# A two-layer graph network: the stores of three stages move from ScalarE's queue to SyncE's

## What was changed

ScalarE issues no store any more. SyncE issues each behind the loads of the same step, with a fixed lag after the load of the newest group: `table0` 11 steps, `x1_dram` 7, `table1` 9, `out` 8. Each store still waits for the same semaphores; as SyncE works in order, a load that stands after a store waits for that store's data too. Sizes, layouts, buffers and all computation stay.

```diff
@@ -556,8 +556,15 @@
 
                     need(sp, S[f"x_in{slot}"], 16 * r)
                     sp.dma_start(xb[:, eighth(u, 0), :, :], rows4(x, g)).then_inc(S[f"x_in{slot}"], 16)
-
-            rounds(sp, load_nodes, 0)
+                g = grp(i, u, 11)
+                if g:
+                    g, slot, r = g
+
+                    sp.wait_ge(S["n_evac"], g + 1)
+                    sp.wait_ge(S["n_col"], g + 1)
+                    sp.dma_start(runs4(table0, g), flat(ya[:, slot, :, :])).then_inc(S[f"t0_out{slot}"], 16)
+
+            rounds(sp, load_nodes, 11)
 
 
             for k in range(4):
@@ -587,10 +594,22 @@
 
                     need(sp, S["x1_rdy"], n - 3)
                     sp.dma_start(xb[:, slot, :, :], rows4(x, n)).then_inc(S[f"xl_in{slot}"], 16)
+                n = grp(i, u, 7)
+                if n:
+                    n, slot, r = n
+
+                    sp.wait_ge(S["x1_rdy"], n + 1)
+                    sp.dma_start(runs4(x1_dram, n), flat(x1[:, slot, :, :])).then_inc(S[f"x1_out{slot}"], 16)
+                n = grp(i, u, 9)
+                if n:
+                    n, slot, r = n
+
+                    sp.wait_ge(S["t1_rdy"], n + 1)
+                    sp.dma_start(runs4(table1, n), flat(h[:, slot, :, :])).then_inc(S[f"t1_out{slot}"], 16)
 
 
             sp.wait_ge(S["n_h"], GROUPS)
-            rounds(sp, load_layer0, 4)
+            rounds(sp, load_layer0, 9)
 
 
             for k in range(4):
@@ -609,10 +628,19 @@
 
                     need(sp, S[f"xx_in{slot}"], 16 * r)
                     sp.dma_start(flat(xb[:, eighth(u, 0), :, :]), runs4(x1_dram, g)).then_inc(S[f"xx_in{slot}"], 16)
+                n = grp(i, u, 8)
+                if n:
+                    n, slot, r = n
+
+                    sp.wait_ge(S["o_y"], n + 1)
+                    sp.dma_start(rows4(out, n), x1[:, slot, :, :]).then_inc(S[f"y_out{slot}"], 16)
 
 
             sp.wait_ge(S["x1_rdy"], GROUPS)
-            rounds(sp, load_layer1, 0)
+            rounds(sp, load_layer1, 8)
+
+            for k in range(4):
+                sp.wait_ge(S[f"y_out{k}"], 16 * LAPS[k])
 
 
         @block.gpsimd
@@ -1262,14 +1290,6 @@
                     act.wait_ge(S["n_tp"], g + 1)
                     need(act, S["n_mm"], g - 1)
                     A(hT[:, slot % 2, :], bank[4 + slot % 2][:, :], ACT.Relu).then_inc(S["n_hT"], 1)
-                g = grp(i, u, 6)
-                if g:
-                    g, slot, r = g
-
-                    act.wait_ge(S["n_evac"], g + 1)
-                    act.wait_ge(S["n_col"], g + 1)
-                    act.dma_start(runs4(table0, g), flat(ya[:, slot, :, :])).then_inc(S[f"t0_out{slot}"], 16)
-
             rounds(act, node_step, 6)
             act.wait_ge(S["deg_sum"], 2)
             A(dsq[:, 1:3, :], deg[:, 1:3, :], ACT.Sqrt).then_inc(S["deg_sqrt"], 1)
@@ -1290,8 +1310,6 @@
                     n, slot, r = n
                     act.wait_ge(S["l_stats"], n + 1)
                     A(sd[:, slot, :], mv[:, slot, :, 1], ACT.Sqrt, bias=eps_t[:, :]).then_inc(S["l_sd"], 1)
-                    act.wait_ge(S["x1_rdy"], n + 1)
-                    act.dma_start(runs4(x1_dram, n), flat(x1[:, slot, :, :])).then_inc(S[f"x1_out{slot}"], 16)
                 g = grp(i, u, 1)
                 if g:
                     g, slot, r = g
@@ -1318,8 +1336,6 @@
                         ins = A(h[:, slot, j, :], x1[:, slot, j, :], ACT.Relu, bias=bi1[:, slot, j:j + 1],
                                 scale=sc1[:, slot, j:j + 1])
                     ins.then_inc(S["t1_rdy"], 1)
-                    act.wait_ge(S["t1_rdy"], n + 1)
-                    act.dma_start(runs4(table1, n), flat(h[:, slot, :, :])).then_inc(S[f"t1_out{slot}"], 16)
 
 
             act.wait_ge(S["tables_rdy"], 2)
@@ -1346,11 +1362,6 @@
                         ins = A(agg[:, slot % 2, j, :], bank[4 + slot % 2][:, j * D:(j + 1) * D], ACT.Copy,
                                 scale=scale_of(2, n, j))
                     ins.then_inc(S["o_agg"], 1)
-                n = grp(i, u, 8)
-                if n:
-                    n, slot, r = n
-                    act.wait_ge(S["o_y"], n + 1)
-                    act.dma_start(rows4(out, n), x1[:, slot, :, :]).then_inc(S[f"y_out{slot}"], 16)
                 n = grp(i, u, 2)
                 if n:
                     n, slot, r = n
@@ -1390,10 +1401,8 @@
                 act.wait_ge(S[f"x1_out{k}"], 16 * LAPS[k])
                 act.wait_ge(S[f"t1_out{k}"], 16 * LAPS[k])
             repeat_first(S["r_in0"], 64)
-            rounds(act, layer1_step, 8)
-
-            for k in range(4):
-                act.wait_ge(S[f"y_out{k}"], 16 * LAPS[k])
+            rounds(act, layer1_step, 6)
+
 
 
 # ---- launch: one core; rows padded to whole tiles, indices and edges laid out by tile ----

```

## What the kernel has to compute

```python
h = relu(layernorm(x))
transf = h @ W_node + b_node
edg = edge_attr @ W_edge + b_edge
norm = rsqrt(deg_src)[src] * rsqrt(deg_dst)[dst]          # degrees + 1
agg = segment_sum(norm * relu(transf[src] + edg), dst)
x = x + relu(agg + relu(transf + root) / deg_dst)         # layer 0
h = relu(layernorm(x))
fh = h * deg_dst ** -0.5                                  # degree at least 1
agg = segment_sum(fh[src], dst) * deg_dst ** -0.5
out = concat(h, agg) @ W + b
x = x + out / norm2(out)                                  # layer 1
```

## Baseline

| | us |
|---|---|
| median of 3 runs | 1392.33 (1387.72 to 1394.73) |
| the profiled execution | 1389.91, its span 1388.1 |
| TensorE / VectorE / ScalarE / GpSimd busy | 1204.0 / 1149.0 / 991.3 / 1029.0 |
| SyncE's queue | 131.12 MB, 31.4% of 16 DMA engines |
| ScalarE's queue | 102.99 MB, 21.2% |
| GpSimd's queue (gathers) | 51.63 MB, 15.0% |

### One profiled run, no edit

One profiled execution on the slowest core, in us unless ns is written; L12 is line 12 of the kernel. 1 busy time (PEld: TensorE's weight loads), 2 busy tenths in 40 slices (PEclk: granted clock), 3 DMA queues, 4 the chain that ended last, 5 costly groups with the idle time before them and its releaser, 6 DMA issues. The chain is left out here.

```text
span 1388.1 us, 35307 instructions
## 1 busy us (share of the span) xinstructions
PE 1204.0 (87%) x8474; PEld 982.9 (71%) x8474; DVE 1149.0 (83%) x4534; ACT 991.3 (71%) x3437; POOL 1029.0 (74%) x1327
## 2 busy tenths in 40 slices
PE   6886999976999898888899871899999999999997
PEld 3434777753766666666677651899888888999987
DVE  8997677785999999999989982589878878888887
ACT  6884777741778888888888872567776767776666
POOL 5776999977777777777777724777777777777770
PEclk9997999986999999999999985899999999999999
DMA  4004999954899999999999964255555555555553
GB/s 131 1 1 136 289 290 284 287 180 138 266 307 317 329 326 324 322 321 309 312 297 312 318 212 136 66 144 157 160 156 144 157 153 148 159 160 144 156 151 108
DMA packets 267869, 288.28 MB, mean 208 GB/s; under 512 B 27228, under 2 KB 179655, under 8 KB 267659
## 3 DMA queue, kind: packets, MB, share of 16 engines
q1 hardware_dynamic: 148490, 131.12, 31.4%
q10 hardware_dynamic: 94080, 102.99, 21.2%
q0 software_dynamic: 25088, 51.63, 15.0%
HBM read 182.66 MB, written 102.96 MB: 206 GB/s over the span
## 5 line engine op out<-in xcount | busy, mean ns | idle before, releaser
L1120 PEld LDWEIGHTS bank<-ring,pick 128*128 128x128 f32 x3344 | 404.0, 195 | 159.3 <-issue 158.5
L621 POOL DMA_INDIRECT ring<-table,src_use x392 | 392.2, 1001 | 155.2 <-issue 148.2
L1120 PE MATMUL bank<-ring,pick 128*128 x3344 | 430.5, 283 | 82.6 <-DMA ring<-table,src_use 33.1
L621 POOL DMA_INDIRECT gath<-table,src_use x392 | 382.4, 976 | 129.0 <-issue 120.5
L876 DVE TENSOR_TENSOR pick<-iota,rel 128x512 f32<-128x512 f32 x209 | 135.0, 690 | 115.4 <-PE bank L1120 108.4
L1346 ACT ACTIVATE agg<-bank,scales 128x128 f32<-128x128 f32 x392 | 112.1, 368 | 159.7 <-PE bank L1120 159.7
L647 POOL TENSOR_SCALAR h<-xb,rs,nb 128x128 f32<-128x128 f32 x392 | 171.5, 450 | 14.7 <-DVE nb L777 14.4
L1286 ACT ACTIVATE q<-ya,scales 128x128 f32<-128x128 f32 x392 | 125.3, 390 | 73.1 <-DVE scales L910 62.4
L1318 ACT ACTIVATE h<-x,bi,sc 128x128 f32<-128x128 f32 x392 | 161.3, 493 | 0.6 <-ACT h L1318 0.5
L1076 PE MATMUL bank<-w,hT 128*128 128x128 f32 x784 | 156.7, 282 | 1.8 <-DVE hT L995 1.0
L876 DVE TENSOR_TENSOR pick<-bank,rel 128x512 f32<-128x512 f32 x209 | 134.0, 686 | 23.6 <-issue 12.8
(11 more groups left out here) (134 smaller groups left out, 2178.4 us busy)
## 6 DMA issues: line engine op xcount, KB each, us to landing
xb<-in_x SPq DMA_DIRECT2D x196, 256.0 KB, 4.7
table<-ya ACTq DMA_DIRECT2D x98, 258.0 KB, 3.9
ya<-table SPq DMA_DIRECT2D x98, 258.0 KB, 4.6
edge<-in_edgeT SPq DMA_DIRECT2D x98, 256.0 KB
x_dram<-x ACTq DMA_DIRECT2D x98, 256.0 KB
table<-h ACTq DMA_DIRECT2D x98, 256.0 KB
xb<-x_dram SPq DMA_DIRECT2D x98, 256.0 KB
out<-x ACTq DMA_DIRECT2D x98, 256.0 KB
```

Source lines behind the costliest of these rows:

```text
L621: pool.indirect_dma_start(out=dst, out_offset=None, in_=table, in_offset=bass.IndirectOffsetOnAxis(ap=col, axis=0)).then_inc(landed, 16)
L1120: return mm(sums_out(layer, par, j), pick[:, par, k * T + j, :], ring_flat[:, k * w:][:, bass.ds(place[j], w)], start=k == 0 and j % in_ba ...
```

## Measured

Run time went up by 0.53%.

| | before | after |
|---|---|---|
| median, us | 1390.06 (8 runs, 1387.72 to 1394.73) | 1397.05 (8 runs, 1394.79 to 1401.63) |
| ratio, 95% interval | | 1.0053 (1.0036 to 1.0069) |
| span of the profiled execution, us | 1388.1 | 1393.2 |

The account below looks back on a forecast made before the run. The prediction took GpSimd to bound all three long stages and counted 2 us won where the pipeline drains and no stall on SyncE: 1392 - 2 = 1390 us, 8 times in 10 between 1372 and 1404 us.

Parts of the forecast that it names:

- GpSimd paces layer 0, so the rest counts for little: Layer 0: gathers and pauses fill 393 of 400 us on GpSimd; of about 8 us possible, 2 us counted.
- The stores' new place costs no stall, as the loads run ahead: SyncE, loads and stores issued in turn: the loads run two or more steps ahead, so no stall was counted.
- One queue may carry less than two: Node stage, slower case: x late on one queue, GpSimd starves, a tenth of 175 us, making 1408 us; chance 0.25.
- The gathers may land sooner: Faster case: a third of TensorE's 33.0 us in 400 waiting for gathers saved, about 1378 us; chance 0.28.
- ScalarE's wait for its own relu comes back, about 2 us: Layer 0: ScalarE's wait ahead of the table1 store, 6.9 us in 400, goes; 2 us won where the pipeline drains.
- Layer 1: Last stage: gathers 392.2 us plus idle time ahead of them 155.2 us, together 547 us, the whole layer; no gain counted.

## Review

### Why the prediction was wrong

The prediction was 1390 us, a gain of 2 us on the 1392 that three runs had given; the kernel took 1397.05 us, 1.0053 times the time before (1.0036 to 1.0069), which eight runs put at 1390.06.

**The main cause.** In layer 0 SyncE issues the store of `x1_dram` as soon as VectorE has written the new x, and that of `table1` right behind it: 0.93 and 0.56 us (medians) ahead of the moment at which VectorE's sequencer loads one word of the SBUF tensor `wide` into a register. With stores that fresh, that load takes 577 ns instead of 305 (medians in layer 0), nothing covers it, and VectorE's idle time ahead of the next one-hot matrices grew from 18.2 to 38.2 us, of which 11.7 us came back as other waits of VectorE shrank. The median step of layer 0 rose from 4.76 to 5.00 us, and layer 1 began 5.2 us later. With the same stores on the same queue, held back until that load was over, the load took 307 ns and the kernel 1386.42 us; with the load moved to where VectorE has work queued, and the stores left as they are, it took 1385.42 us.

**"GpSimd paces layer 0, so the rest counts for little"** failed. GpSimd was busy or between two gathers for 393 of 400 us and hardly waited for a buffer, which was read as cover for everything else. It did set the pace of the kernel before, but with little to spare: a group's four gathers with their pauses took about 5.0 us (393 us for 315 gathers), and VectorE, busy 373 of the same 400 us, 4.76 us for its median step. GpSimd starts up to eight groups ahead, and layer 1 starts when the last group has been computed and stored, not when it is gathered. Before the change the computation caught up: from a group's last gather to the write of its x it took 36.5 us in the first group and 27.5 in the last. With steps of 5.00 us it did not (37.9 and 40.1 us), so the last gather started 6.5 us sooner (802.66 against 809.17 us) and the layer still ended later. A second register load in each step of the kernel before made the median step 5.58 us and the kernel 62 us slower, where a layer with the gathers alone as its limit would have hidden it.

**"The stores' new place costs no stall, as the loads run ahead"** was right about the loads from DRAM, and failed as a term of the sum put at nothing. Those loads came hardly later: TensorE waited 1.2 us in 400 for edges. But only buffers and queues were asked about. That a store can slow something else by the moment at which it is issued had no term; it cost about 7 us.

**"One queue may carry less than two"**, the way to slower that was named, did not happen. The node stage kept its length (GpSimd's rows of it end at 298.0 us before and 298.4 after), with 267 against 266 GB/s in it. With all loads and stores still on SyncE's queue, and the stores of layer 0 held back until VectorE's register load was over, the kernel took 1386.42 us. The section "Issuing engines are not separate DMA queues" of the Trainium skill's page "DMA: Bandwidth & Descriptors" says that DMAs run on the same 16 DMA engines whichever engine starts them, and that issuing from several saves issue time alone; these runs agree.

**"The gathers may land sooner"**, the way to faster, did not happen either. TensorE's wait for them, 33.0 us in 400 before, left the list after the change, as VectorE had become slower and no longer caught up with them: with VectorE's register load out of the way and the stores on SyncE's queue, TensorE waited 31.6 us for gathers.

**"ScalarE's wait for its own relu comes back, about 2 us"**: the wait went (6.9 us in 400 before, none after), but VectorE's longer step took its place. What is left of the gain could show only with the register load out of the way: 1385.42 us with SyncE's stores against 1387.83 with ScalarE's. The runs of the two overlap (1379.46 to 1389.32 and 1383.60 to 1392.03), so a gain of about 2 us is possible and not shown.

**Layer 1** was forecast unchanged and was: 542.0 us from its first gather to the end, in both kernels. The forecast counted 547 us for it, the gathers and the idle time ahead of them, and came near by luck. That sum counts in the 35.9 us in which GpSimd waited for layer 0 to end, and leaves out the last 30 us, behind the last gather. That wait was the sign that layer 1 hangs on the computation of layer 0: it grew to 47.6 us, and with it the idle time of the gathers' row from 155.2 to 166.9.

Not settled: why the kernel with the held-back stores is 0.3% faster than the kernel before, rather than equal to it; its profiled span (1387.6 against 1388.1 us) does not show the gain. Nor is it shown why the gathers themselves ended 6.5 us sooner after the change.

### What to carry to other kernels

An engine that hardly waits covers a slower neighbour only as far as the neighbour has time to spare: compare the median step of each engine, look at what the end of the stage depends on, and at how the gap between an item fetched and the same item finished changes over the stage. When DMAs are moved to another engine, the moments at which they go change too, so look for what runs in the first microsecond behind them. A register load for an index or a branch belongs where the engine has operations queued: here that move made a change which cost 7 us harmless.

### What the runs showed of the hardware

A load of one SBUF word into a register of VectorE's or TensorE's sequencer takes 0.30 to 0.33 us (medians), and 0.52 to 0.59 us in the median, up to 1.2 us, when a store from SBUF to DRAM was issued 0.50 to 1.25 us earlier, on SyncE's queue or ScalarE's. The effect does not end there: with VectorE's load moved in the kernel before, a store of ScalarE's mostly stood 1.25 to 1.75 us ahead of it, and the median of layer 0 was still 0.48 us; with the stores held back, 2.4 us ahead, it was 0.31. A load from DRAM was not seen to do that: in layer 1 of the kernel before, 84 register loads of TensorE stood 0.5 to 1.5 us behind the issue of a load of x, and none took over 342 ns. There the stores of `out` were issued at other moments; after the change they came ahead of some of TensorE's loads, as this line of both traces (900 to 1350 us) shows:

```profile
L1107 PEldq TENSOR_LOAD <-ring_at x86: 326/331/342, 903.6 to 1346.5; - x86
```

```profile
L1135 PEldq TENSOR_LOAD <-ring_at x86: 325/334/922, 902.7 to 1346.7; - x86
```

Operations on data show no such difference: the building of the one-hot matrices took 686 ns on average before and after. In the Trainium skill the page "SBUF — State Buffer", section "Who interferes with whom", states that DMA has ports of its own and contends with no compute engine. The operations agree, with the same 686 ns; the register loads of VectorE's sequencer, with 577 ns against 305, do not. By which path such a load reads SBUF, no run here shows.
